# Two attention stages of 16 batches as one chain of 32, a shorter lead-in, and masks of 256 instead of 384 columns

## The chip, the cores and the metric

The kernel runs on one core of a Trainium2 chip. The metric is the device time of one execution in microseconds (us). Engines are TensorE (PE; its weight loads are shown apart as PEld), VectorE (DVE), ScalarE (ACT), GpSimd (POOL) and the DMA queue that SyncE issues to (SP).

## The reference

The input is 16 batches of 256 tokens with 128 features. Four residual blocks follow each other: a gated linear attention, an FFN block (attention of 16 heads without a mask over all 256 tokens, then a mixture of 8 experts), a causal attention with position bias, and the same FFN block with the same weights again. Cut to what the change touches:

```python
def _L0_attn_b_ref(x, Wq, bq, Wk, bk, Wv, bv, Wo, bo):          # stage "b"
    scores = jnp.einsum('bhqd,bhkd->bhqk', q, k) / math.sqrt(D) + bias[None]
    scores = jnp.where(causal[None, None], scores, -jnp.inf)
    probs = jax.nn.softmax(scores, axis=-1)
    out = jnp.einsum('bhqk,bhkd->bhqd', probs, v).transpose(0, 2, 1, 3).reshape(B, S, E)
    return out @ Wo.T + bo
...
def _msa(x, w_qkv, w_proj):                                      # stages "f1" and "f2"
    attn = jax.nn.softmax(jnp.einsum('bhnd,bhmd->bhnm', q, k) * (1.0 / np.sqrt(DK)), axis=-1)
    y = jnp.einsum('bhnm,bhmd->bhnd', attn, v)
    return y.transpose(0, 2, 1, 3).reshape(b, n, d) @ w_proj
...
x = x + attn_a(_layernorm(x))
x = x + ffn(_layernorm(x))     # f1, then experts
x = x + attn_b(_layernorm(x))  # b
x = x + ffn(_layernorm(x))     # f2, then experts
```

## The kernel before

The program runs its stages one after another: linear attention, attention f1, experts, attention b, attention f2, experts. The three attention stages share one set of functions (`attn_vector`, `attn_gpsimd`, `attn_scalar`, `attn_tensor`, `attn_sync`, one for each engine), which are called per stage with the name of the stage ("f1", "b" or "f2").

In a stage, a batch is normalised (`norm_0` statistics, `aggregate`, POOL's `rstd`, `norm_1`; an f batch has a second norm: `norm_1_stats`, `norm_2`), turned and projected on TensorE (`project_in` L1134, `project` L1147 to L1153), read back (`heads_out`), split by POOL into bf16 parts (`split_qk` L901 to L910), sent by SP to DRAM (`parts_out`, ten DMAs) and read back as stacked rows of all heads (`stack_in`, four DMAs) into one of four slots (`RING`). With `AHEAD` = 3 this happens three batches ahead of the batch whose output is made.

Scores are computed twice. The first time (`scores_0`, `scores_1`, L1179 to L1186, banks ps0 and ps1) is only for the row maxima (`row_max`, L703 or L707 on VectorE). POOL splits the maxima (`split_max`), TensorE turns them (L1207), ScalarE copies them (L1057) and SP writes them into the slot as three more rows (`max_rows`, L1393). The second time the scores come transposed with the maximum already subtracted (`scores_t_0`, `scores_t_1`, L1190 to L1195, banks ps2 and ps3), and ScalarE takes the exponential (`probs`, L1068). `values` (L1221, L1225) multiplies with the values, `output` (L1240) turns the result, VectorE divides (`normalize`), and TensorE projects it (`attended` L1247, `project_out` L1254).

A `step` is one batch: 16 heads, and in each head the scores for the maxima of the head that lies `LEAD` = 9 heads ahead (mostly of the next batch) beside the transposed scores of this head. Odd and even heads lie on opposite halves of the array's rows, so the two kinds run side by side. Other work is tied to a head number: the projection of a later batch to heads 0 and 2, `output` of the batch before to head 5, the turned maxima to head 11. Every engine runs its own instructions in the order in which the code writes them, and semaphores keep the engines apart. `passes` runs the lead-in (`prologue`: three batches projected, a fourth normalised, then all maxima of batch 0 and nine of batch 1), 16 steps (the middle ones in a loop), and `finish`.

In stage b the scores of a head take 384 columns of a bank: three blocks of 128, since queries of the first half see only keys of the first half. Ahead of the scores, `mask` (L1174) writes -1e30 above the diagonal with a matmul of all 384 columns, whose middle block is zeros, and the scores are added to it. Before b and before f2, `stack_rows` (L1347, L1348) writes constant rows (position bias or zeros) into all four slots: 16 DMAs.

Of the kernel before, what the change touches and what calls it, by code (L numbers as in the profile page):

```python
# [8 lines left out]
BF16 = mybir.dt.bfloat16  # L9
# [57 lines left out]
def build(nc, io):  # L67
    with ExitStack() as ctx:
# [18 lines left out]
        later_k = sb("later_k", [P, CAUSAL], BF16)  # L87
        later_q = sb("later_q", [P, CAUSAL], BF16)
# [513 lines left out]
        def passes(eng, off, prologue, step, finish):  # L602

            n = len(RING)
            prologue(off)
            for j in range(3):
                step(off + j, j, j, j, 2, True, True)
            with eng.Fori(0, B // n - 2) as i:
                for j in range(3, n + 3):
                    step(i * n + (off + j), i * n + j, j % n, 3, 2, True, True)  # L610
            for j in range(B - 2 * n + 3, B):
                step(off + j, j, j % n, 3, min(B - 1 - j, 2), j + AHEAD < B, j + AHEAD + 1 < B)
            finish(off + B - 1, B - 1, (B - 1) % n)

        def coming_scores(p, r, h, nxt):
            n, head = divmod(h + LEAD, AH)
            return (p + 1 + n, (r + 1 + n) % 4, head) if n < nxt else None
# [19 lines left out]
        def attn_vector(dve, run):  # L637
# [27 lines left out]
            def norm_0(p, j, r):  # L665
                stats(p, 0, tokens(j))
# [44 lines left out]
            def row_max_end(p, r):  # L711
                if not ffn:
                    dve.wait_ge(S["mx"].sem, S["mx"].at(p, AH))
                    m3, nm = a_m3s[r % 2].rearrange("p (h c) -> p h c", c=3), a_nms[r % 2]
                    nc.vector.tensor_copy(nm[:, 0:AH], m3[:, :, 0]).then_inc(S["nm"].sem, 1)
                    nc.vector.tensor_tensor(nm[:, AH:], m3[:, :, 1], m3[:, :, 2], ALU.min).then_inc(S["nm"].sem, 1)
# [77 lines left out]
            def prologue(p):  # L794
                for n in range(AHEAD):
                    if run == "b" and n in CHUNKS:
                        dve.wait_ge(back[CHUNKS.index(n)], 16)
                    norm_0(p + n, n, n)
                    aggregate(p + n, 0)
                    norm_1(p + n, n, n)  # L800
                    norm_1_stats(p + n, n, n)
                    if ffn:
                        aggregate(p + n, 1)
                    norm_2(p + n, n, n)
                    heads_out(p + n, n, n)
                norm_0(p + AHEAD, AHEAD, AHEAD)
                aggregate(p + AHEAD, 0)
                norm_1(p + AHEAD, AHEAD, AHEAD)
                norm_1_stats(p + AHEAD, AHEAD, AHEAD)
                if ffn:  # L810
                    aggregate(p + AHEAD, 1)
                norm_2(p + AHEAD, AHEAD, AHEAD)
# [3 lines left out]
                for h in range(AH):  # L816
                    row_max(p, 0, h)
                row_max_end(p, 0)
                for h in range(LEAD):
                    row_max(p + 1, 1, h)  # L820

            def step(p, j, r, prev, nxt, ahead, more):
                coming = (p + AHEAD, j + AHEAD, (r + AHEAD) % 4)
                after = (p + AHEAD + 1, j + AHEAD + 1, r)
                for h in range(AH):
                    due = coming_scores(p, r, h, nxt)
                    if due:
                        row_max(*due)
                        if due[2] == AH - 1:
                            row_max_end(due[0], due[1])  # L830
                    if more and h == 0:
                        norm_0(*after)
                    if more and h == 1:
                        aggregate(p + AHEAD + 1, 0)
                    if ffn and prev > 1:
                        routed(h, p - 2, prev > 2, (r + 1) % 2)
                    if ahead and h == 3:
                        heads_out(*coming)
                    if prev and h == 6:
                        normalize(p - 1)  # L840
                    if prev and h == 9:
                        residual(p - 1, j - 1, (r - 1) % 4)
                    if prev and ffn and h == 10:
                        aggregate(p - 1, 2)
                    if more and h == 11:
                        norm_1(*after)
                        norm_1_stats(*after)
                    if prev and ffn and h == 12:
                        norm_y(p - 1)
                    if more and ffn and h == 12:  # L850
                        aggregate(p + AHEAD + 1, 1)
                    if more and h == 14:
                        norm_2(*after)

            def finish(p, j, r):
                if ffn:
                    for h in range(4):
                        routed(h, p - 1, True, r % 2)
                normalize(p)
                residual(p, j, r)  # L860
                if ffn:
# [955 lines left out]
```

## Time and profile before

| | |
|---|---|
| median of three timed runs | 2023.9 us (2012.5 to 2026.64) |
| the profiled execution | 2014.74 us, span 2012.9 us |
| busy: PE, DVE, ACT, POOL | 1601.7 (80%), 1125.5 (56%), 719.1 (36%), 579.1 (29%) us |
| mean granted TensorE clock | 0.822 of 2.4 GHz |
| chain that ended last, by engine | PE 64%, DVE 14%, issue 8%, POOL 6% |

The page cuts the span into 40 slices of 50.3 us. Linear attention takes about the first eleven, f1 runs from 552 us to 950, the first experts to 1090, b to 1475, f2 from there to 1875, and the second experts to the end. "Issue" in a chain is time in which the engine waited for nothing that the profile shows; a granted clock of 0.5 is 1.2 GHz and 1.0 is 2.4 GHz.

### The profile page before, as it was taken

How to read it: one execution, taken by the hardware profiler on the slowest of the kernel's cores; microseconds unless marked ns; L12 is line 12 of the kernel's file. 1: busy time of each engine (PE TensorE's matmuls, PEld its weight loads, DVE VectorE, ACT ScalarE, POOL GpSimd, SP SyncE). 2: the span in 40 equal slices, each digit the busy share in tenths (PEclk: the TensorE clock that was granted, in tenths of full speed). 3: DMA queues.
4: the chain of work that ended last, by engine and by line, in shares of the span. 5: the costliest groups of instructions: out<-in, count | busy, mean ns of one | idle time of the engine just before them, and what ended most of it. 6: DMA issues, size and time to landing. Idle time of an engine off the chain costs nothing.

```text
span 2012.9 us, 39617 instructions
## 1 busy us (share of the span) xinstructions
PE 1601.7 (80%) x11828; PEld 1000.5 (50%) x11829; DVE 1125.5 (56%) x3020; ACT 719.1 (36%) x1476; POOL 579.1 (29%) x1059
## 2 busy tenths in 40 slices
PE   3889889898626888887497799999945887888498
PEld 2677767777512444444375244444422444444276
DVE  2665665666426877773243465565425777775243
ACT  0111111111003655564242044454512565565143
POOL 1010000100032455542243222222022454553234
PEclk9767677676667998897698599999966898898599
DMA  6000000000041333430223333333122333331122
GB/s 187 1 0 0 0 0 0 0 0 0 0 104 44 87 87 90 90 81 18 65 79 103 79 81 82 79 81 73 27 63 59 81 92 86 84 91 39 48 79 58
DMA packets 125168, 116.66 MB, mean 58 GB/s; under 512 B 17255, under 2 KB 107885, under 8 KB 125028
## 3 DMA queue, kind: packets, MB, share of 16 engines
q1 hardware_dynamic: 119396, 102.34, 22.2%
q0 software_dynamic: 5632, 12.63, 1.8%
q8 instruction: 66, 1.08, 0.2%
q14 instruction: 74, 0.61, 0.1%
HBM read 61.13 MB, written 53.65 MB: 57 GB/s over the span
## 4 chain that ended last, share of the span: by engine, by line
PE 64%; DVE 14%; issue 8%; POOL 6%; SPq 3%; ACT 3%; DMA 1%; DVEq 0%; POOLq 0%; ACTq 0%
PE ps L1174 5%; PE ps L500 5%; PE ps L1221 5%; PE ps L1486 4%; PE ps L1500 3%; PE ps L1225 3%; PE ps L1179 3%; PE ps L1240 2%; PE ps L495 2%; PE ps L1186 2%; DVE a_nm L703 2%; PE ps L1147 2%; DVE g_e L703 2%; PE ps L1491 2%; PE ps L1181 2%
## 5 line engine op out<-in xcount | busy, mean ns | idle before, releaser
L1068 ACT ACTIVATE a_P<-ps 128x512 f32<-128x512 f32 (+1 forms) x384 | 215.3, 565 | 257.3 <-PE ps L1195 249.6
L703 DVE TENSOR_REDUCE a_nm<-ps 128x2 f32<-128x512 f32 x256 | 167.9, 682 | 68.5 <-PE ps L1186 65.1
L707 DVE TENSOR_REDUCE g_e<-ps 128x3 f32<-128x384 f32 x256 | 139.2, 555 | 110.6 <-PE ps L1186 104.0
L703 DVE TENSOR_REDUCE g_e<-ps 128x2 f32<-128x512 f32 x256 | 168.6, 681 | 55.6 <-PE ps L1186 54.0
L1179 PE MATMUL ps<-a_ks,a_qs 54*128 54x256 bf16 x384 | 107.9, 304 | 99.1 <-DVE a_nm L703 61.2
L1190 PE MATMUL ps<-a_qs,a_ks 57*128 57x256 bf16 x576 | 162.8, 290 | 2.5 <-ACT a_P L1068 1.2
L1186 PE MATMUL ps<-a_ks,a_qs 54*128 54x256 bf16 x576 | 160.6, 300 | 0.0
L1195 PE MATMUL ps<-a_qs,a_ks 57*128 57x256 bf16 (+1 forms) x576 | 148.9, 265 | 0.0
L1179 PEld LDWEIGHTS ps<-a_ks,a_qs 54*128 54x128 bf16 x384 | 35.4, 95 | 184.9 <-DVE a_nm L703 94.8
L890 POOL TENSOR_SCALAR a_ve<-a_mv 128x2 f32<-128x2 f32 x112 | 24.7, 220 | 347.0 <-DVE a_mv L650 346.9
L414 POOL TENSOR_SCALAR g_sv<-g_ss 128x8 f32<-128x8 f32 x16 | 3.2, 198 | 351.6 <-DVE g_ss L346 351.6
L879 POOL DMA_INDIRECT row_sorted<-a_row,a_pr x64 | 65.6, 1025 | 126.0 <-DVE a_pr L635 116.2
L500 PE MATMUL ps<-g_xnT,g_wc 128*128 128x256 f32 x384 | 97.8, 416 | 0.0
L1174 PE MATMUL ps<-later_k,identb 128*128 128x384 bf16 x256 | 90.1, 354 | 8.9 <-DVE g_e L707 8.5
L1068 ACT ACTIVATE g_rt<-ps 128x512 f32<-128x512 f32 (+1 forms) x96 | 53.9, 562 | 117.1 <-PE ps L1195 117.0
L500 PEld LDWEIGHTS ps<-g_xnT,g_wc 128*128 128x128 f32 x384 | 84.0, 219 | 22.4 <-issue 9.7
L1486 PE MATMUL ps<-m_w,g_o 128*128 x160 | 87.9, 632 | 1.7 <-issue 1.0
L893 POOL TENSOR_TENSOR a_rs<-a_ve,neg_half 128x2 f32<-128x2 f32 x112 | 82.4, 735 | 21.0 <-POOL a_ve L890 21.0
L1174 PE MATMUL ps<-later_q,identb 128*128 128x384 bf16 x256 | 84.3, 329 | 1.7 <-ACT a_P L1068 0.6
L1532 ACT ACTIVATE g_o<-ps,a_colsf 128x128 f32<-128x128 f32 x80 | 36.6, 458 | 115.0 <-PE ps L1478 114.8
L1073 ACT COPY g_A<-ps 128x512 f32<-128x512 f32 x96 | 55.9, 583 | 47.8 <-PE ps L1225 47.6
L1563 DVE COPY g_ek<-ps 128x512 f32<-128x512 f32 x40 | 27.7, 691 | 76.9 <-PE ps L1491 73.8
(306 smaller groups left out, 4714.2 us busy)
## 6 DMA issues: line engine op xcount, KB each, us to landing
qk_parts<-a_pt SPq DMA_DIRECT2D x192, 96.0 KB, 2.3
qk_parts<-a_pt SPq DMA_DIRECT2D x288, 64.0 KB, 2.1
a_qs<-qk_parts SPq DMA_DIRECT2D x72, 192.0 KB, 3.7
a_ks<-qk_parts SPq DMA_DIRECT2D x72, 192.0 KB, 4.3
g_A<-row_sorted SPq DMA_DIRECT2D x40, 128.5 KB
g_B<-row_sorted SPq DMA_DIRECT2D x40, 128.5 KB, 2.1
g_wc<-qk_parts SPq DMA_DIRECT2D x24, 192.0 KB, 4.0
g_cw<-qk_parts SPq DMA_DIRECT2D x24, 192.0 KB, 4.4
```

Source lines behind the costliest of these rows:

```text
L500: ins = nc.tensor.matmul(out, g_wc[:, (n * KS + s) * P:(n * KS + s + 1) * P], g_xnT[:, s:s + T], start=(s == 0), stop=(s == KS - 1))
L703: nc.vector.tensor_reduce(a_nms[r % 2].rearrange("p (t h) -> p t h", t=TB)[:, :, slot(h)], ps[h % 2][:].rearrange("p (t c) -> p t c", t=TB ...
L707: nc.vector.tensor_reduce(a_m3s[r % 2][:, 3 * slot(h):3 * slot(h) + 3], ps[h % 2][:, 0:CAUSAL].rearrange("p (t c) -> p t c", c=P), AXX, AL ...
L893: nc.gpsimd.tensor_tensor(a_rs[li][:], a_ve[li][:], neg_half[:, 0:TB], ALU.pow).then_inc(S[f"rstd{li}"].sem, 1)
L1068: nc.scalar.activation(a_P[h % NP][:, 0:W], ps[2 + h % 2][:, 0:W], ACT.Exp).then_inc(S["PT"].sem, 1)
L1174: nc.tensor.matmul(out[:, 0:CAUSAL], identb[:], later[:], start=True, stop=False)
L1179: nc.tensor.matmul(out[:, 0:T], q[:, 0:P], kk, start=True, stop=True)
L1186: nc.tensor.matmul(out[:, cols], q[:, P:T], kk, start=ffn, stop=True).then_inc(S["S"].sem, 1)
L1190: nc.tensor.matmul(out[:, 0:T], kk[:, 0:P], q, start=ffn, stop=ffn)
L1195: nc.tensor.matmul(out[:, last[0]], kk[:, P:T], last[1], start=ffn, stop=True).then_inc(S["ST"].sem, 1)
L1221: nc.tensor.matmul(bank[col:col + VA, c:c + T], va[:, 0, h, :], a_P[h % NP][:, 0:T], start=True, stop=not ffn)
L1486: nc.tensor.matmul(ps[r][:], m_zT[r], m_w1[:, bass.ds(e * HID, HID)], start=True, stop=True).then_inc(M["h"].sem, 1)
```

## The change

Stages b and f2 become one chain: the functions of a stage are returned by name (`vector_work`, `tensor_work` and so on), and `passes` walks over 32 batches and asks `near(q)` which stage the batch q places ahead or behind belongs to. There is no `finish` of b and no lead-in of f2. f1 is a chain of one stage. SP rewrites the constant rows of a slot (`slot_rows`) when the first four batches of f2 come to it.

The lead-in of f1 and of b prepares two batches instead of three ahead of the maxima; the third batch and the fourth batch's norms stand between the maxima of batch 0.

In b the order of the three score blocks becomes: second-half queries with first-half keys (no mask, started by its own matmul), then the two diagonal blocks. `mask` covers these two alone. The matmul of 256 columns in `scores_1` is cut into two of 128, and so is that of the transposed scores.

```diff
+        def passes(eng, chain, prologue, step, finish):
...
+            prologue(chain[0], RUN[chain[0]])
+            for c, run in enumerate(chain):
+                for j in range(3):
+                    fixed(c, j)
+                with eng.Fori(0, B // n - 2) as i:
+                    for j in range(3, n + 3):
+                        step(lambda q: (run, i * n + (RUN[run] + j + q), i * n + (j + q), (j + q) % n), 3, 4)
+                for j in range(B - 2 * n + 3, B):
+                    fixed(c, j)
+            finish(chain[-1], RUN[chain[-1]] + B - 1, B - 1, (B - 1) % n)
...
             def mask(out, later):
                 if not ffn:
-                    nc.tensor.matmul(out[:, 0:CAUSAL], identb[:], later[:], start=True, stop=False)
+                    nc.tensor.matmul(out[:, P:CAUSAL], identb[:], later[:], start=True, stop=False)
...
-                    nc.tensor.matmul(out[:, 0:P], q[:, 0:P], kk[:, 0:P], start=False, stop=False)
+                    nc.tensor.matmul(out[:, T:CAUSAL], q[:, 0:P], kk[:, 0:P], start=False, stop=False)
...
-                cols = slice(T, 2 * T) if ffn else slice(P, CAUSAL)
-                nc.tensor.matmul(out[:, cols], q[:, P:T], kk, start=ffn, stop=True).then_inc(S["S"].sem, 1)
...
+                nc.tensor.matmul(out[:, P:T], q[:, P:T], kk[:, P:T], start=False, stop=True)
+                nc.tensor.matmul(out[:, 0:P], q[:, P:T], kk[:, 0:P], start=True, stop=True).then_inc(S["S"].sem, 1)
...
+            def prologue(run, p):
+                do = work[run]
...
+                do["rstd"](p + 1, 1, 1, 1)
+                do["keep_xn"](p + 1, 1, 1)
+                do["rstd"](p + 2, 2, 2, 0)
+                do["split_qk"](p + 1, 1, 1)
...
-            def step(p, j, r, prev, nxt, ahead, more):
-                if ahead:
-                    parts_out(p + AHEAD, (r + AHEAD) % 4)
-                if nxt:
+            def step(near, before, left):
+                run, p, _, r = near(0)
+                if left >= AHEAD:
+                    coming_run, coming, j, _ = near(AHEAD)
+                    parts_out(coming, (r + AHEAD) % 4)
+                    if coming_run == "f2" and isinstance(j, int) and j < len(RING):
+                        sp.wait_ge(stacked_const, 16 * 4 * (2 * len(RING) + j))
+                        slot_rows(sp, "f", j)
+                if left:
                     max_rows(p + 1, (r + 1) % 4)
...
-            attn_vector(dve, "b")
-            dve.wait_ge(common["x"].sem, common["x"].at(2 * B, 0))
-            attn_vector(dve, "f2")
+            attn_vector(dve, ("b", "f2"))
```

How the order moves on three engines, one row for each instruction, with the semaphores that it waits for. First TensorE in a head of a middle step of b, before. ps0 takes the scores for the maxima, ps3 the transposed ones; identb is the mask's weight.

```order
L1174 MATMUL ps0<-later_k,identb 128x384 [waits a_mx]
L1170 REGISTER_ALU
L1174 MATMUL ps3<-later_q,identb 128x384 [waits a_PT]
L1181 MATMUL ps0<-a_ks1,a_qs1 128x128
L1190 MATMUL ps3<-a_qs0,a_ks0 128x256
L1186 MATMUL ps0<-a_ks1,a_qs1 128x256
L1195 MATMUL ps3<-a_qs0,a_ks0 128x128
```

A head of a middle step after the change (g_wc and g_cw are the fourth slot's rows):

```order
L1238 MATMUL ps0<-later_k,identb 128x256 [waits a_mx]
L1238 MATMUL ps3<-later_q,identb 128x256 [waits a_PT]
L1245 MATMUL ps0<-g_cw,g_wc 128x128
L1260 MATMUL ps3<-a_qs1,a_ks1 128x128
L1252 MATMUL ps0<-g_cw,g_wc 128x128
L1253 MATMUL ps0<-g_cw,g_wc 128x128
L1267 MATMUL ps3<-a_qs1,a_ks1 128x128
L1268 MATMUL ps3<-a_qs1,a_ks1 128x128
```

Both masks lose 128 columns; L1186 has become L1252 and L1253, and what L1190 and L1195 did is now in L1260, L1267 and L1268. L1267 stands behind L1253, where L1190 stood alone with all its columns.

VectorE in the lead-in of f1, before: the norms of the fourth batch (a_st, a_mv, a_h) and then the row maxima of batch 0 (TENSOR_REDUCE from ps0 and ps1).

```order
L644 BN_STATS a_st0<-x 128x6 x2
L650 BN_AGGR a_mv0<-a_st0 128x2 [waits a_st0]
L650 BN_AGGR a_mv0<-a_st0 128x2
L656 TENSOR_SCALAR g_e<-x,a_mv0,a_rs0 128x128 [waits a_mv0,a_rstd0,f_xk]
...
L656 TENSOR_SCALAR a_h<-g_e,a_mv1,a_rs1 128x128 [waits f_mv1,f_rstd1,a_hT]
L656 TENSOR_SCALAR a_h<-g_e,a_mv1,a_rs1 128x128
L703 TENSOR_REDUCE a_nm<-ps0 128x2 [waits a_S]
L703 TENSOR_REDUCE a_nm<-ps1 128x2 [waits a_S]
L703 TENSOR_REDUCE a_nm<-ps0 128x2 [waits a_S]
```

After, from the first maximum on; the norms are those of the third batch:

```order
L713 TENSOR_REDUCE a_nm<-ps0 128x2 [waits a_S]
L652 BN_STATS a_st0<-x 128x6 x2
L713 TENSOR_REDUCE a_nm<-ps1 128x2 [waits a_S]
L658 BN_AGGR a_mv0<-a_st0 128x2 [waits a_st0]
L658 BN_AGGR a_mv0<-a_st0 128x2
L713 TENSOR_REDUCE a_nm<-ps0 128x2 [waits a_S]
L664 TENSOR_SCALAR g_e<-x,a_mv0,a_rs0 128x128 [waits a_mv0,a_rstd0,f_xk]
L664 TENSOR_SCALAR g_e<-x,a_mv0,a_rs0 128x128
L652 BN_STATS a_st1<-g_e 128x6 [waits a_xn]
L652 BN_STATS a_st1<-g_e 128x6
L713 TENSOR_REDUCE a_nm<-ps1 128x2 [waits a_S]
```

The maxima start two batches earlier, and pieces of the norms of the third and fourth batch stand between them.

SP's queue in the step of b's batch 13, before: the maxima of batches 14 and 15 follow each other, then come the constant rows for f2.

```order
L1393 DMA a_qs2<-a_mT 3x8x256 [waits a_mTs]
L1393 DMA a_qs2<-a_mT 3x8x256
L1393 DMA g_wc<-a_mT 3x8x256 [waits a_mTs]
L1393 DMA g_wc<-a_mT 3x8x256
L1347 DMA a_qs0<-in_c_qrows_f_dram 6x2048 [waits a_ST]
```

After, in the same step, from the last two parts of f2's batch 0 on (a_pt):

```order
L1483 DMA qk_parts0<-a_pt 64x2x256 [waits a_p2]
L1483 DMA qk_parts0<-a_pt 64x2x256
L1454 DMA a_qs0<-in_c_qrows_f_dram 6x2048 [waits stacked_const]
L1455 DMA a_ks0<-in_c_krows_f_dram 9x2048
L1454 DMA a_qs0<-in_c_qrows_f_dram 6x2048
L1455 DMA a_ks0<-in_c_krows_f_dram 9x2048
L1502 DMA a_qs2<-a_mT 3x8x256 [waits a_mTs]
L1502 DMA a_qs2<-a_mT 3x8x256
L1497 DMA a_qs0<-qk_parts0 48x2048 [waits stacked_const,a_parts_out,a_stack]
```

The parts of f2's batch 0 and the constant rows of its slot now stand ahead of the maxima of b's batch 14.

## Rows read from the trace of the kernel before

**Rows 1.** Busy time by stretch: start:end, length, busy of each engine (count), clock, DMA.

```profile
core 0: us, PE busy (x) PEld busy (x) DVE busy (x) ACT busy (x) POOL busy (x), PEclk, DMA share, GB/s
552.60:621.20 68.60, 20.66 (x84) 10.24 (x86) 26.00 (x73) 5.02 (x13) 19.99 (x35) 0.57 0.35 77
1090.20:1147.60 57.40, 35.48 (x121) 15.93 (x121) 22.16 (x60) 2.77 (x5) 15.17 (x24) 0.50 0.49 116
1180.00:1430.00 250.00, 247.12 (x2345) 120.22 (x2346) 143.16 (x374) 116.72 (x253) 59.40 (x115) 1.00 0.36 77
1467.90:1543.30 75.40, 25.04 (x121) 13.04 (x120) 27.56 (x78) 6.58 (x17) 19.95 (x35) 0.57 0.33 70
1570.00:1820.00 250.00, 205.73 (x1977) 109.71 (x1975) 189.61 (x604) 145.80 (x293) 129.09 (x262) 0.90 0.39 89
```

**Rows 2.** Chain of waits, 1405 to 1600 us: start, duration, engine, tile, line.

```profile
1404.99 1.02 PE ps L1240 x8
1422.98 1.02 PE ps L1240 x8
...
1569.69 1.02 PE ps L1240 x8
1590.27 1.02 PE ps L1240 x8
```

**Rows 3.** Timeline of two middle steps of b: start, duration, engine, line, operation.

```profile
1300.98 1.09 PE L1240 MATMUL ps<-ident,g_A 128*128 128x128 f32 x8
...
1321.78 1.09 PE L1240 MATMUL ps<-ident,g_A 128*128 128x128 f32 x8
```

**Rows 4.** Timeline of SP at the end of b, first of 16 such rows.

```profile
1467.95 0.29 SPq L1347 DMA_DIRECT2D a_qs<-in_c_qrows_f_dram  x1
```

**Rows 5.** SP's waits, 1180 to 1430 us: total, times, longest.

```profile
SPq L1393 <- ACT a_mT L1057: 25.2, 12, 2.5
```

**Rows 6.** Chain of waits in the lead-in of f1.

```profile
581.04 0.20 POOL a_ve L890
...
582.24 0.61 DVE g_e L656 x2
...
587.23 1.22 PE ps L1147 x2
...
594.38 0.20 POOL a_ve L890
...
599.12 1.21 DVE a_nm L703 x2
```

**Rows 7.** Chain of waits in the lead-in of b.

```profile
1112.13 0.20 POOL a_ve L890
...
1122.52 0.20 POOL a_ve L890
...
1124.24 0.48 DVE g_e L707
```

**Rows 8.** Timeline of one head in a middle step of b.

```profile
1302.60 0.34 PE L1174 MATMUL ps<-later_k,identb 128*128 128x384 bf16 x1
...
1302.70 0.56 DVE L707 TENSOR_REDUCE g_e<-ps 128x3 f32<-128x384 f32 x1 [1.17 <-PE ps L1186]
1302.77 0.33 PE L1174 MATMUL ps<-later_q,identb 128*128 128x384 bf16 x1
...
1303.03 0.23 PE L1181 MATMUL ps<-a_ks,a_qs 54*128 54x128 bf16 x1
...
1303.04 0.10 PEld L1186 LDWEIGHTS ps<-a_ks,a_qs 54*128 54x128 bf16 x1
...
1303.10 0.27 PE L1186 MATMUL ps<-a_ks,a_qs 54*128 54x256 bf16 x1
...
1303.32 0.34 PE L1174 MATMUL ps<-later_k,identb 128*128 128x384 bf16 x1
```

**Rows 9.** Timeline around the end of a middle step of b.

```profile
1309.32 0.29 PE L1207 MATMUL ps<-identb,a_mp 128*48 128x128 bf16 x2
...
1310.38 1.58 SPq L1393 DMA_DIRECT2D a_qs<-a_mT  x2
...
1313.36 0.32 PE L1174 MATMUL ps<-later_q,identb 128*128 128x384 bf16 x1
```

More of the change, by code:

```diff
@@ L869, in dispatch, with finish @@
+            def finish(run, p, j, r):
+                do = work[run]
+                for h in range(4):
+                    do["routed"](p - 1, j - 1, r - 1, h)
+                do["normalize"](p, j, r)
+                do["residual"](p, j, r)
+                do["aggregate"](p, j, r, 2)
+                do["norm_y"](p, j, r)
+                for h in range(4):
+                    do["routed"](p, j, r, h)
+            passes(dve, chain, prologue, step, finish)
         def dispatch(pool, S, p, r):
@@ L1283, in prologue, with attn_tensor @@
+        def attn_tensor(pe, chain):
+            work = {run: tensor_work(pe, run, chain) for run in chain}
+            def prologue(run, p):
+                do = work[run]
+                for n in range(2):
+                    do["project_in"](p + n, n, n)
+                    do["project"](p + n, n, n)
                 for h in range(0, AH, 2):
+                    if h == 6:
+                        do["project_in"](p + 2, 2, 2)
+                    if h == 8:
+                        do["project"](p + 2, 2, 2)
@@ L1291, in prologue @@
                 for h in range(LEAD):
                     if h == LEAD_MAX:
-                        max_rows(p)
-                    scores_ready(p + 1, h)
-                    mask(ps[h % 2], later_k)
-                    scores_0(h, 1)
-                    scores_1(h, 1)
-            def step(p, j, r, prev, nxt, ahead, more):
-                last_out = {AT_OUT: output, AT_ATTENDED: attended, AT_PROJECT: project_out, AT_Z: turn_z}
+                        do["max_rows"](p, 0, 0)
+                    do["scores_ready"](p + 1, 1, 1, h)
@@ L1301, in step, with do @@
+                    do["mask_k"](p + 1, 1, 1, h)
+                    do["scores_0"](p + 1, 1, 1, h)
+                    do["scores_1"](p + 1, 1, 1, h)
+            def step(near, before, left):
+                def do(q, name, *more):
+                    run, p, j, r = near(q)
+                    work[run][name](p, j, r, *more)
                 for h in range(AH):
-                    due = coming_scores(p, r, h, nxt)
+                    n, head = divmod(h + LEAD, AH)
+                    due = n < min(left, 2)
@@ L1339, in stack_rows, with finish @@
+            def finish(run, p, j, r):
+                do = work[run]
+                do["values"](p, j, r, AH - 4)
+                do["output"](p, j, r)
+                do["attended"](p, j, r)
+                do["project_out"](p, j, r)
+                do["turn_z"](p, j, r)
+                do["logits"](p, j, r)
+            passes(pe, chain, prologue, step, finish)
         def stack_rows(sp, run):
```

501 lines of the change are left out of this document (269 added, 232 removed).

## The prediction

> **What bounds the kernel now.** I read the page first (engines, the 40 slices, the chain), then a table of busy time by stretch, then the chain of waits around each place that the diff touches, then the timeline of one masked head. The stretches differ [rows 1]. In the middle of the masked stage "b" TensorE is busy 247 of 250 us at full clock (1.00), so there its time is the time. In the middle of f2 it is busy 206 of 250 and nothing in the diff touches its work. The lead-ins are the opposite: in the 75.4 us from the last transposed scores of b (1467.9) to the first of f2 (1543.3) TensorE works 25.0 us at a granted clock of 0.57 (mostly the lower level, 1.2 GHz), and the lead-ins of f1 and b look alike. There the kernel waits for a chain of small dependent pieces.
>
> **Seam between b and f2.** I count it from one row to its twin: the eight transposes of the attended output (L1240) come once per step, always in the sixth head. They start at 1404.99 in the step of b's batch 12 and at 1569.69 in the second step of f2 [rows 2], 164.7 us for five steps (batches 13, 14, 15 of b, 0 and 1 of f2). Chained, five steps follow each other without drain and lead-in. Their price lies between a b step without projection, 18.0 (1404.99 to 1422.98), and a whole b step, 20.8 [rows 3]; a whole f2 step is 20.6 (1569.69 to 1590.27). The last two steps of b now compute scores of f2, which have no mask matmul ahead of them, and the first two steps of f2 have no routing of an earlier f2 batch, so I take 19.6, in the middle: 98, which saves 66.7. The work of the old lead-in is not free, it is what makes these five steps full ones.
>
> SP gets four more DMAs in each of four steps (the constant rows of a slot, 0.29 us of issue each [rows 4], 1.2 together), and they stand ahead of the copy of the maxima. The cover is SP's own wait for those maxima: 25.2 us in 12 steps, 2.1 a step [rows 5]. So nothing is added; with no cover it would be 4 x 1.2 = 5. Ends: 5 x 18.0 gives -74.7, 5 x 20.8 plus 5 gives -55.7.
>
> **Lead-in of f1.** Each batch is a serial chain: POOL's first step for the third batch begins at 581.04 and for the fourth at 594.38, 13.3 us apart, and the first row maximum waits until 599.12 because VectorE's norms of the third and fourth batch stand ahead of it [rows 6]. The new order puts them between the maxima of batch 0. At most that saves 13.3 + 4.7 = 18.0. Given back is what now sits inside the 16 maxima: two norms of 0.61 for each of two batches on VectorE (2.4, and their statistics besides), the third projection on TensorE (1.22 for its first half, about 3 for all, an estimate from that row), and waits for POOL, whose split of batch 1 now stands behind the first step for batch 2, which needs a statistic that VectorE takes only after the first maximum. I put these at 8 and take -10; ends 0 and -18.
>
> **Lead-in of b.** Same move, smaller batches: 10.4 us from the third to the fourth (1112.13 to 1122.52), 1.7 more to the first maximum [rows 7]. At most -12.1. POOL's split of batch 1 waits in the same way, heads_out of batch 2 now stands between two maxima, and SP sends the maxima of batch 0 only after the rows of batch 2. I take -5; ends 0 and -12.
>
> **Masks.** One masked head takes 0.72 us start to start [rows 8]: mask for the scores, 0.17 later the mask for the transposed ones, 0.26 later the first score matmul, 0.29 later the next head. A mask of 384 columns streams in 0.17, so 256 take 0.113 and the two masks save 0.113 a head. Added are two matmuls of 128 columns; the columns of scores in each half of the array stay 384, because the old 256-column matmul is cut in two. But the second half of the cut stands in TensorE's queue ahead of the other side's next matmul, which used to start at once. If starts keep the queue's order, that side ends one 128-column matmul later; L1181 has 128 columns and the next matmul of its half starts 0.07 after it (1303.03 to 1303.10). Net -0.05 a head.
>
> How much of it reaches the step's end is set by a second chain. From the transposes of the maxima in head 11 (1309.32) over ScalarE's copy and SP's two DMAs (1310.38) to the mask of the next step's first transposed head (1313.36) go 4.0 us [rows 9], and at present TensorE arrives there just as the rows land. So only the eleven heads ahead count: 11 x 0.05 = 0.55 a step, over the twelve b steps outside the seam -6.6. VectorE's release is as tight: the reduction that started at 1302.70 ends at 1303.26 and the next mask starts 0.06 later. Ends: -0.113 in eleven heads is -15. At the other end every weight load of an added matmul lies open: the load between two matmuls on the same half (L1186) is 0.10, twice that less 0.113 is +0.09 in 16 heads, +1.4 a step, +17.
>
> The Trainium skill ("TensorE: Matmul & The Clock Gate", Part 3, on what overlaps) says that a weight load overlaps a running matmul only where the row groups differ, which would speak against cutting one matmul into two on the same half. The rows speak the other way: the load of L1186 at 1303.04 lies wholly beside L1181 on the same half, and its matmul starts 0.07 after L1181 started. By the page's rule the masks would cost +17 instead of giving 6.6.
>
> **Sum**, on the profiled execution's own 2014.7 (span 2012.9 and 1.8 around it): 66.7 + 10 + 5 + 6.6 = 88.3 less, 1926. The three timed runs lie at 2012.5 to 2026.6, their median 9.2 above the profiled one; I put the forecast a little above the sum, at 1930.
>
> **Rivals.**
> - *The masks give all their columns.* Then the second cut matmul holds nobody up. Speaks for it: the two halves run side by side in rows 8; against: the maxima's chain and VectorE's release, both tied already. -15 instead of -6.6: 1922.
> - *The masks cost.* Each added weight load lies open, +1.4 a step. Against it is the load in rows 8, for it the short 128-column matmuls that leave little to hide behind. +17 instead of -6.6 and three seam steps 1.4 longer: 1930 + 28 = 1958. It is what the rule above would do here.
> - *The seam does not close.* Steps of both kinds meet in strict queues: POOL's splits, the norms of f2 on VectorE behind b's maxima, ScalarE taking over heads_out. If each of the five steps waits 5 us, they take 124 and save 40: 1957. Against it: in f2's own steps the same neighbours run at 20.6. It would also be the case in which the chain does not do what it says.
> - *Not faster.* The place is the same cut: a matmul that starts a new accumulation beside one that continues, and waits until the array is empty, as the first score matmul does after a mask (0.26 from start to start in rows 8). Two such waits a head are +0.52 - 0.113 = 0.41, in 256 heads 104 us, against 82 from the seam and the lead-ins: 2014.7 - 82 + 104 = 2037. It decides from 82 / 256 = 0.32 us a head. Against it: L1181 and L1186 already follow each other without that wait.
>
> **How the numbers follow.** Forecast 1930: 0.60. All columns 0.13, masks cost 0.13, seam not closed 0.11, not faster 0.03. About one per cent is what a measurement of this kernel can tell from no change. All cases but the last lie far below 2024 - 1%, so faster has 0.96, same 0.01, slower 0.03. Forecast's own bounds (seam -74.7 to -55.7, lead-ins -30 to 0, masks -15 to -6.6) do not meet all at one end; I take 1905 at the lower end, and at the upper end 1960, which takes in both cases at 1957 and 1958. Left out are the far case and the lower tail.
>
> **What the profile after would show.** Seam: the eight output transposes in the step of b's batch 12 and those in f2's second step about 98 us apart in start, and no stretch of granted clock near 0.5 between. SP: its wait for the copied maxima still above zero in the four steps with slot rows. Masks: a head at about 0.67 us start to start; at 0.61 the first rival, at 0.8 the second, above 1.0 the last. Lead-ins: the first exponential of f1 about 10 us earlier after the first statistic than now, that of b about 5. The forecast is wrong if one of the five steps shows TensorE waiting several us for POOL or VectorE, or if b's steps are longer than 20.8.

## The result and the profile after

The changed kernel takes 1943.9 us (median of four runs, 1943.7 to 1944.5) where the kernel before, run beside it, takes 2025.3 (2012.5 to 2031.7): a ratio of 0.959, 95% interval 0.956 to 0.962. The profiled execution has a span of 1941.9 us; 1.9 lie around it. The page of the changed kernel:

```profile
span 1941.9 us, 40698 instructions
PE 1583.4 (82%) x12340; PEld 1020.1 (53%) x12341; DVE 1124.9 (58%) x3020; ACT 713.9 (37%) x1476; POOL 578.5 (30%) x1059
PEclk9677676767656989897689669999989988989599
...
q8 instruction: 78, 1.28, 0.3%
```

Busy times have hardly moved; what went is time in which nothing ran. But in b, where [rows 1] have a granted clock of 1.00 over 250 us, TensorE now runs at half clock (0.5) from 1283.7 to 1290.5, from 1420.2 to 1430.5 and from 1447.6 to 1457.8; in the clock row of the page that is no more than the 8 of the 30th slice. To find where the 71.0 us between the two spans (2012.9 and 1941.9) went, I cut both by the same rows: the first statistic of a stage, the first output transposes (L1240 before, L1314 now), the output transposes of the step of b's batch 12 and of f2's second step, and the first matmul of the experts. The difference is the time after less the time before; the forecast is the prediction's term for it. All times in us:

| stretch | before | after | difference | forecast |
|---|---|---|---|---|
| f1, first statistic to first output | 95.4 | 83.1 | -12.3 | -10 |
| f1, first output to first experts | 339.6 | 345.0 | +5.4 | 0 |
| b, first statistic to first output | 85.9 | 85.7 | -0.2 | -5 |
| b, eleven steps from there | 228.7 | 225.6 | -3.1 | -6.1 |
| seam, five steps | 164.7 | 103.1 | -61.6 | -66.7 |
| f2, second output to second experts | 341.0 | 341.0 | 0 | 0 |

The rest moves by under 1 us. The chain of the changed kernel in the seam, where [rows 2] stood before:

```profile
1395.25 1.02 PE ps L1314 x8
...
1414.15 1.02 PE ps L1314 x8
...
1437.54 1.03 PE ps L1314 x8
...
1460.99 1.02 PE ps L1314 x8
...
1479.44 1.02 PE ps L1314 x8
...
1498.37 1.02 PE ps L1314 x8
```

Five steps of 18.9, 23.4, 23.5, 18.5 and 18.9. Three are shorter than the 19.6 forecast for each, two are almost 4 longer. The table of stretches, of the first four of them, says what those two have in common (columns: stretch; length, then busy time of PE, PEld, DVE, ACT, POOL; granted clock, DMA share, GB/s):

```profile
1395.20:1414.10 18.90, 18.12 (x227) 10.25 (x223) 12.59 (x37) 10.11 (x24) 6.51 (x13) 1.00 0.41 87
1414.10:1437.50 23.40, 21.98 (x227) 11.58 (x223) 13.01 (x35) 10.42 (x25) 6.69 (x13) 0.78 0.34 75
1437.50:1460.90 23.40, 21.29 (x196) 11.30 (x192) 14.70 (x35) 10.50 (x25) 6.68 (x13) 0.78 0.34 75
1460.90:1479.40 18.50, 16.39 (x183) 9.00 (x179) 13.40 (x34) 10.74 (x25) 6.62 (x13) 1.00 0.43 95
```

The first two rows hold the same 227 matmuls, yet PE's busy time is 3.9 us longer in the second, at a granted clock of 0.78 instead of 1.00. What came ahead of it is in the timeline of all engines (start, length, engine, line; in brackets the idle time before):

```profile
1416.29 0.17 DVE L725 COPY a_nm<-g_e 128x16 f32<-128x16 f32 x1
...
1416.32 1.16 POOL L939 TENSOR_TENSOR a_pt<-a_r,a_pt 128x512 bf16<-128x512 f32 x1 [0.18 <-POOL a_pt L936]
...
1416.37 1.14 DVE L726 TENSOR_TENSOR a_nm<-g_e 128x16 f32<-128x16 f32 x1
...
1418.26 0.44 PE L1321 MATMUL ps<-ident,a_at 128*128 128x128 f32 x2 [1.28 <-DVE a_at L736]
```

L726, an operation on 16 columns, takes 1.14 us, and ends 0.03 after POOL's subtraction (L939). Everything VectorE has to do for `attended` (L1321) waits behind it, and TensorE stands idle for 1.28 us, where it is 0.42 in an ordinary step of b (1273.12). The granted clock drops at 1420.2 and is back at 1430.5. At 1439.77, 23.4 us later, L726 takes 1.14 again, TensorE is idle for 1.30, and the clock is at half from 1447.6 to 1457.8. In every other step L726 takes 0.17:

```profile
L726 DVE TENSOR_TENSOR a_nm<-g_e x8: 165/166/1140, 1128.4 to 1416.4; 128x16 f32<-128x16 f32 x8
L726 DVE TENSOR_TENSOR g_e<-g_e x8: 165/168/1140, 1154.3 to 1439.8; 128x16 f32<-128x16 f32 x8
```

(Shortest, median and longest in ns; the two tiles alternate from batch to batch.) In an ordinary step of b it passes just ahead of POOL: 1272.21 against 1272.44. In the two long steps the coming batch is one of f2, whose heads ScalarE and not VectorE takes over. POOL's split is released by ScalarE and begins 0.74 ahead of the step's output transposes (1413.41 against 1414.15); in an ordinary step VectorE releases it, 0.26 ahead (1269.54 against 1269.80).

A second place that the forecast did not have: the step of b from 1269.8 to 1294.9 takes 25.1 us, the other ten up to the seam 20.0 to 20.1. TensorE's rows there and the stretches around them:

```profile
1281.12 0.22 PE L1268 MATMUL ps<-a_qs,a_ks 57*128 57x128 bf16 x1
1283.96 0.39 PE L1238 MATMUL ps<-later_k,identb 128*128 128x256 bf16 x1 [2.62 <-issue]
```
```profile
1277.40:1281.30 3.90, 3.90 (x58) 1.92 (x56) 3.03 (x7) 2.93 (x7) 0.00 (x0) 1.00 0.19 47
1281.30:1284.00 2.70, 0.08 (x3) 0.05 (x1) 0.59 (x2) 0.49 (x2) 0.00 (x0) 0.95 0.66 168
1284.00:1290.50 6.50, 6.50 (x46) 3.57 (x47) 2.22 (x7) 2.43 (x5) 0.94 (x2) 0.50 0.32 55
```

"Issue" means that no wait is shown; it is the place where the loop over four steps jumps back. Half clock follows here too (0.50 in the third row). The third place is b's first step, from SP's rows, ScalarE's and PE's:

```profile
1130.96 0.36 ACT L1107 COPY a_mT<-ps 48x256 bf16<-48x256 bf16 x1 [16.71 <-PE ps L1280]
```
```profile
1133.42 0.31 SPq L1497 DMA_DIRECT2D a_qs<-qk_parts  x1
...
1135.17 1.62 SPq L1502 DMA_DIRECT2D a_qs<-a_mT  x2
```
```profile
1139.71 0.40 PE L1238 MATMUL ps<-later_q,identb 128*128 128x256 bf16 x1 [3.90 <-DMA a_qs<-a_mT]
```

The turned maxima of batch 0 are ready at 1131.3, but SP still has to write batch 2 out, wait until it lands and stack it; it sends them at 1135.17. TensorE, with nothing left that does not need them, waits 3.9 us. So b's first exponential comes only 1.6 us earlier after the first statistic than before (56.8 for 58.4), and TensorE then works 13.4 us at half clock (to 1154.0), before 5.1 (1148.6 to 1153.7).

### The profile page after: what moved, and what is told of

Same layout as the page of the kernel before. It is cut to its first block, busy times and chain, and to the rows that moved or that the text cites. A ratio compares the mean times of both kernels' runs of the same rounds, so it can differ in the third digit from the quotient of the medians.

```text
span 1941.9 us, 40698 instructions
## 1 busy us (share of the span) xinstructions
PE 1583.4 (82%) x12340; PEld 1020.1 (53%) x12341; DVE 1124.9 (58%) x3020; ACT 713.9 (37%) x1476; POOL 578.5 (30%) x1059
## 3 DMA queue, kind: packets, MB, share of 16 engines
q8 instruction: 78, 1.28, 0.3%
## 4 chain that ended last, share of the span: by engine, by line
PE 44%; DVE 11%; issue 7%; SPq 3%; DMA 3%; POOL 2%; ACT 1%; DVEq 0%; POOLq 0%; ACTq 0%
PE ps L1294 5%; PE ps L1600 4%; PE ps L1614 3%; PE ps L1298 3%; PE ps L1243 3%; PE ps L1238 3%; PE ps L1314 3%; DVE g_e L713 2%; PE ps L1211 2%; DVE a_nm L713 2%; PE ps L1328 2%; PE ps L1605 2%; PE ps L1250 2%; PE ps L1245 1%; PE ps L1212 1%
## 5 line engine op out<-in xcount | busy, mean ns | idle before, releaser
L1243 PE MATMUL ps<-a_ks,a_qs 54*128 54x256 bf16 x384 | 108.4, 298 | 76.8 <-DVE a_nm L713 38.4
L919 POOL TENSOR_SCALAR a_ve<-a_mv 128x2 f32<-128x2 f32 x112 | 24.6, 219 | 385.8 <-DVE a_mv L658 380.3
L1258 PE MATMUL ps<-a_qs,a_ks 57*128 57x256 bf16 x384 | 108.6, 294 | 2.4 <-ACT a_P L1118 1.2
L1250 PE MATMUL ps<-a_ks,a_qs 54*128 54x256 bf16 x384 | 108.1, 297 | 0.0
L1265 PE MATMUL ps<-a_qs,a_ks 57*128 57x256 bf16 x384 | 107.2, 290 | 0.0
L1238 PE MATMUL ps<-later_k,identb 128*128 128x256 bf16 x256 | 76.6, 301 | 19.8 <-DMA a_ks<-qk_parts 7.9
L1238 PE MATMUL ps<-later_q,identb 128*128 128x256 bf16 x256 | 73.4, 287 | 8.4 <-DMA a_qs<-a_mT 5.2
```

What stands on the lines that cost most here:

```text
L1238: nc.tensor.matmul(out[:, P:CAUSAL], identb[:], later[:], start=True, stop=False)
L1243: nc.tensor.matmul(out[:, 0:T], q[:, 0:P], kk, start=True, stop=True)
L1250: nc.tensor.matmul(out[:, T:2 * T], q[:, P:T], kk, start=True, stop=True).then_inc(S["S"].sem, 1)
L1258: nc.tensor.matmul(out[:, 0:T], kk[:, 0:P], q, start=True, stop=True)
L1265: nc.tensor.matmul(out[:, T:2 * T], kk[:, P:T], q, start=True, stop=True).then_inc(S["ST"].sem, 1)
```

## The experiments

Nine kernels; each differs from the changed kernel by the edit shown. Line numbers are those of the changed kernel. Their stretches, cut as above (us):

| kernel | f1 to 1st output | f1 rest | b to 1st output | b, 11 steps | seam | f2 rest | median time |
|---|---|---|---|---|---|---|---|
| changed kernel | 83.1 | 345.0 | 85.7 | 225.6 | 103.1 | 341.0 | 1943.9 |
| no_chain | 82.8 | 346.0 | 85.3 | 225.8 | 154.9 | 341.1 | 1996.7 |
| three_ahead | 95.3 | 335.4 | 84.5 | 225.8 | 99.6 | 348.0 | 1954.4 |
| old_masks | 82.6 | 341.7 | 87.2 | 228.7 | 102.9 | 340.3 | 1946.9 |
| straight_b | 83.2 | 345.7 | 86.4 | 220.0 | 105.8 | 350.7 | 1947.3 |
| maxima_first | 82.9 | 341.4 | 81.5 | 224.6 | 106.8 | 340.3 | 1937.0 |
| one_input | 84.4 | 335.6 | 84.3 | 225.8 | 96.0 | 344.5 | 1931.8 |
| pool_order | 84.3 | 339.5 | 86.1 | 225.4 | 94.5 | 353.1 | 1940.6 |
| all_three | 83.0 | 347.0 | 81.8 | 220.1 | 95.4 | 345.4 | 1925.1 |
| pool_all | 83.0 | 341.8 | 79.3 | 220.2 | 95.7 | 350.7 | 1926.8 |

One column must be read first. In f1 after the first output all these kernels, and the one before, run the same instructions, and yet it takes 335.4 to 347.0. The granted clock of that stretch goes with it: 0.87 in the two shortest (three_ahead and one_input), 0.84 in the changed kernel, 0.83 in the longest (all_three), while VectorE's busy time stays at 224 to 225. The rows are those of one_input and all_three:

```profile
636.20:971.80 335.60, 255.08 (x2425) 137.52 (x2421) 224.31 (x753) 178.67 (x358) 154.69 (x318) 0.87 0.32 75
```
```profile
635.30:982.30 347.00, 268.37 (x2424) 143.59 (x2420) 224.56 (x753) 178.72 (x358) 154.72 (x318) 0.83 0.31 73
```

The same holds for f2 (340.3 at 0.85 to 353.1 at 0.81). So the time moves by some 10 us without any edit in those stages, and an edit is judged by its own stretch. Even there kernels with the same code differ: b up to its first output takes 84.3 to 86.4 in the five that share its lead-in and its masks with the changed kernel (no_chain, straight_b, one_input, pool_order and itself).

**no_chain**: the chain undone.

```diff
-            attn_tensor(pe, ("b", "f2"))
+            attn_tensor(pe, ("b",))
+            attn_tensor(pe, ("f2",))
```

(and so for each engine; SP writes the constant rows of all four slots in between.)

> b and f2 become chains of their own again (finish of b, 16 DMAs of constant rows, lead-in of f2); masks and the shorter lead-in stay, f2 has it too now. Theory: the five steps of the seam go from 103.1 to 164.7 less about 10 for f2's shorter lead-in, about 155; the time is 1943.9 + 52 = 1996. The two 23.4 us steps should be gone, since POOL has no split to do in b's last three steps. Rival: most of what the chain gave is the shorter lead-in of f2 in disguise; then the five steps take 130 or less and the time is 1971 or less.

Seam 154.9, median 1996.7. The theory's numbers; the rival (a lead-in in disguise, 130) falls. The 9.8 less than 164.7 are left for f2's shorter lead-in and the masks of b's last steps. No L726 is long here, as the theory says, and the step of 25 us at the loop's jump is still there (25.2).

**three_ahead**: the old lead-ins.

```diff
-                for n in range(2):
+                for n in range(AHEAD):
                     do["norm_0"](p + n, n, n)
...
                     do["norm_2"](p + n, n, n)
-                for n in range(2):
                     do["heads_out"](p + n, n, n)
```

> The shorter lead-in alone is undone: f1 and b prepare three batches and normalise a fourth ahead of all maxima, as in the kernel before. From the first statistic to the first output f1 takes 83.1 us in the changed kernel and 95.4 in the one before, b 85.7 and 85.9. Theory: f1 goes back to 95.4 (+12.3), b stays (what the earlier maxima gave is lost behind SP's stacking of batch 2), so 1943.9 + 12 = 1956. Rival 'clock': the 5 us that f1 lost in its last steps (345.0 from first output to the experts, 339.6 before) belong to the shorter lead-in; then they come back and the time is 1951. Rival 'b counts': b gets longer too, by 5, and the time is 1961.

f1 goes back to 95.3, b does not (84.5, if anything shorter): b's earlier maxima gave nothing. f1's later steps are 9.6 shorter here, but at a granted clock of 0.87; one_input has the short lead-in and the same 335.6, so they don't belong to the lead-in. Of the two rivals neither is borne out. Both collisions of L726 are here too; behind the first the clock stays at 1.00 and the step takes 19.8 (`attended` is L1306 there):

```profile
1418.27 0.44 PE L1306 MATMUL ps<-ident,a_at 128*128 128x128 f32 x2 [1.28 <-DVE a_at L736]
```

**old_masks**: 384 columns, two matmuls of scores a side, old order of blocks.

```diff
-                    nc.tensor.matmul(out[:, P:CAUSAL], identb[:], later[:], start=True, stop=False)
+                    nc.tensor.matmul(out[:, 0:CAUSAL], identb[:], later[:], start=True, stop=False)
...
-                nc.tensor.matmul(out[:, P:T], q[:, P:T], kk[:, P:T], start=False, stop=True)
-                nc.tensor.matmul(out[:, 0:P], q[:, P:T], kk[:, 0:P], start=True, stop=True)
+                nc.tensor.matmul(out[:, P:CAUSAL], q[:, P:T], kk, start=False, stop=True)
```

> The masks alone are undone: 384 columns again, blocks of scores in the old order, two matmuls of scores per side instead of three; chain and shorter lead-in stay. The trace of the changed kernel has b steps of 20.05 (20.79 before) and one of 25.1 at the loop's jump back. Theory 'code': the eight TensorE instructions of a head instead of six no longer let the loop's four steps stay loaded, so with the old masks the 25.1 us step is gone and the instruction queue moves nothing in the second round of the loop; the eleven steps up to the seam take 228.7 as in the kernel before (225.6 now), and the time is 1943.9 + 3 = 1947, some 2 more for the rest of b. Rival 'chain': the jump stalls because of the code of the chain, not of the masks; then the 25 us step stays and the eleven steps take 233, time 1952 or more.

Steps of 20.8, none of 25, eleven in 228.7. The long step goes with the masks while the chain stays, and in no_chain it stays while the chain goes. In the second round of the loop the instruction queue q8 moves nothing, as before; in the changed kernel it moves eight packets of 16 KB between 1282 and 1365, and the pages count 66, 66 and 78 in all (before, old_masks, changed). From the answer for that stretch of the changed kernel (packets, MB, share of 16 engines):

```profile
q8 instruction: 8, 0.13, 0.7%
```

Unexpected: L726 is never long here, but the copy ahead of it is, in the two steps that were long in the changed kernel (here 20.5 and 24.9), again beside POOL's subtraction (1438.46):

```profile
1438.64 1.00 DVE L725 COPY g_e<-g_e 128x16 f32<-128x16 f32 x1
1439.56 0.17 DVE L726 TENSOR_TENSOR g_e<-g_e 128x16 f32<-128x16 f32 x1
```

**straight_b**: b without a loop.

```diff
-                for j in range(3):
+                for j in range(B if run == "b" else 3):
                     fixed(c, j)
+                if run == "b":
+                    continue
```

> All 16 steps of b are written out, without a loop; instructions and their order are the same. Theory 'code': the 25.1 us step of b (1269.8 to 1294.9) begins with 2.62 us in which TensorE stands idle and waits for nothing shown, at the jump back of the loop, followed by half clock from 1283.7 to 1290.5. In the kernel before, the instruction queue moved no packet between 1280.2 and 1377.6 (the second round of the loop), in the changed one nine. Without the jump that step should take 20.1 and the time should be 1943.9 - 5 = 1939. Rival 'fetch anyway': code that is written out has to be read as well and stalls at other places, 1944 or more. Rival 'data': the gap belongs to that batch and stays, 1944.

Eleven steps in 220.0, each 20.0 to 20.2: -5.6, as the theory says, and in none of them does TensorE wait for "issue". The median (1947.3, expected 1939) does not show it, since the seam (105.8, both collisions) and f2 (350.7 at 0.82) were long in this kernel.

**maxima_first**: SP's order in the lead-in.

```diff
                 for n in range(AHEAD):
                     parts_out(p + n, n)
+                    if n == 2:
+                        max_rows(p, 0)
                     stack_in(p + n, n)
-                max_rows(p, 0)
```

> In the lead-ins SP sends the maxima of batch 0 ahead of the stacking of batch 2 (four DMAs and the wait for the ten before them). Theory 'SP order': in b the turned maxima are there at 1131.3, SP issues them at 1135.17 behind that stacking, and TensorE waits 3.9 us from 1135.81; so b's first exponential should come 3 to 4 us earlier after the first statistic (56.8 us now, 58.4 in the kernel before), f1's hardly (57.7 now). Time 1941 to 1940. Rival 'clock': b's first step runs at half clock until 1154.0 in the changed kernel and until 1153.7 in the kernel before, wherever its first exponential stands; if that end depends on uninterrupted work of TensorE, a shorter wait brings full clock forward too and gives more than 4 us (1938 or less); if it does not move, nothing is won (1944).

From the first statistic of b to its first exponential 52.6 instead of 56.8, to the first output 81.5 instead of 85.7: -4.2 each, f1 unchanged. SP now issues the maxima ahead of the stacking:

```profile
1129.25 1.62 SPq L1502 DMA_DIRECT2D a_qs<-a_mT  x2
1131.13 0.33 SPq L1497 DMA_DIRECT2D a_qs<-qk_parts  x1
```

Full clock came forward too, to 56.8 us after the first statistic (1137.8) from 70.1, but was lost again from 1154.8 to 1158.3. The 4.2 is the wait and not the clock. From the first statistic to the first exponential both kernels run the same matmuls at half clock throughout; what went is idle time (first the changed kernel, then maxima_first):

```profile
1083.87:1140.62 56.75, 33.79 (x153) 18.12 (x154) 22.35 (x61) 2.77 (x6) 15.21 (x24) 0.50 0.50 117
```
```profile
1080.97:1133.57 52.60, 33.59 (x153) 18.01 (x154) 22.33 (x61) 2.77 (x6) 15.24 (x24) 0.50 0.50 119
```

From there to the first output both take 28.9: the earlier full clock gave nothing on balance here, where TensorE waits 1.98 for the maxima of batch 1 (until 1153.0) ahead of the stretch at half clock. The median (1937.0) cannot tell theory and rival apart, as the later steps of f1 were 3.6 shorter and the seam 3.7 longer. The other two kernels with this edit (below) lie at 81.8 and 79.3; the five named above at 84.3 to 86.4.

**one_input**: the minimum with one operand.

```diff
-                    nc.vector.tensor_tensor(nm[:, AH:], m3[:, :, 0], m3[:, :, 1], ALU.min)
+                    nc.vector.tensor_reduce(nm[:, AH:], m3[:, :, 0:2], AXX, ALU.min)
```

> One instruction changes: the minimum over the two key halves of the second-half maxima on VectorE (L726) is a reduction with one operand instead of an operation on two. Theory 'shared access': in the two long steps of the seam (23.4 us, 1414.1 and 1437.5) L726 took 1.14 us instead of 0.17 and ended with POOL's subtraction of two SBUF operands (L939, 1.16 us), which started 0.05 us ahead of it; TensorE then stood idle for 1.28 us instead of 0.35, and its granted clock fell from 1.00 to 0.50 for 10.3 us. With one operand L726 should stay below 0.2, no half clock should follow, both steps should take about 18.9, the five seam steps about 94 instead of 103.1, and the time should be about 1935 instead of 1943.9. Rival 'full queues': these two steps hold work of b and of f2 and are simply longer; then both stay at 23.4 and the time at 1944 (2 either way). Third case: the reduction waits for POOL as well, L726 near 1.1 again, 1944.

```profile
1404.41 1.15 POOL L939 TENSOR_TENSOR a_pt<-a_r,a_pt 128x512 bf16<-128x512 f32 x1 [0.18 <-POOL a_pt L936]
```
```profile
1404.46 0.18 DVE L726 TENSOR_REDUCE a_nm<-g_e 128x16 f32<-128x32 f32 x1
```

With POOL's subtraction running since 0.05 us, as in the changed kernel, the reduction takes 0.18. No half clock in the two steps (18.9 and 19.2 us), seam 96.0; in the step behind them 6.8 us of half clock (from 1449.1) have come instead, and it takes 20.2. But the copy L725 starts only 0.04 us ahead of POOL here (1404.37); behind it, it would have been held, by old_masks. This edit is right by a narrow margin.

**pool_order**: the collision removed from the other side.

```diff
                     do(AHEAD, "split_qk")
+                late = left >= AHEAD and near(AHEAD)[0] != near(0)[0]
+                if left >= AHEAD and not late:
+                    do(AHEAD, "split_end")
                 if left:
                     do(1, "split_max")
+                if late:
+                    do(AHEAD, "split_end")
```

> The changed kernel with one edit: in the three steps of b in which a batch of f2 comes, POOL does the last subtraction of the split (L939, 1.16 us) behind the split of the maxima instead of ahead of it, so it cannot run while VectorE ends the maxima. VectorE's instructions stay as they are, with two operands in L726. Theory 'shared access': L725 and L726 take 0.17 each, TensorE's idle time there is 0.35 us instead of 1.28, and the five seam steps take 96 as with the one-operand minimum (95.96) instead of 103.1; time 1936 (5 either way, as f1 and f2 differ from run to run by that much). Rival 'form': what helped was the reduction in itself, and it would have been held too if it had come a little later; then L726 still shows 1.1 us in the seam, five steps 100 or more, 1944. If the maxima of the coming batch are late instead (SP issues the last two DMAs of the split some 2 us later), a wait of TensorE for a_mT shows at the next step's first transposed head.

```profile
L726 DVE TENSOR_TENSOR a_nm<-g_e x8: 164/168/172, 1122.8 to 1411.0; 128x16 f32<-128x16 f32 x8
L726 DVE TENSOR_TENSOR g_e<-g_e x8: 166/168/174, 1149.0 to 1429.8; 128x16 f32<-128x16 f32 x8
```

With its two operands L726 never takes more than 0.174 now, and the seam takes 94.5. The rival falls: the form is the same, and only POOL has moved. The median is 1940.6 because f2 ran at 0.81 (353.1).

**all_three** (one_input, straight_b, maxima_first) and **pool_all** (pool_order, straight_b, maxima_first):

> The changed kernel with the three edits together: minimum with one operand, b written out without a loop, maxima of batch 0 ahead of the stacking of batch 2. By the stretches of the single edits: seam 103.1 to 96.0, eleven steps of b 225.6 to 220.0, b from first statistic to first output 85.7 to 81.5: 7.1 + 5.6 + 4.2 = 17 less than 1943.9, 1927. What TensorE's granted clock does in f1 and f2 has moved these stages by up to 9 us from one run to the next (f1 from first statistic to the experts: 420.0 to 428.9 in kernels that are the same there), so 1918 to 1936. If the edits are worth less together, the seam or b's steps in this trace show it.

> POOL's order as in the run before it, together with b written out without a loop and the maxima of batch 0 ahead of the stacking of batch 2. By the single stretches: seam 96, eleven steps of b 220.0, b from first statistic to first output 81.5; 1943.9 - 17 = 1927, the same as the version with the one-operand minimum (1925.1), within 5. If POOL's order costs something that the one-operand minimum does not, the seam is above 96 and the time above 1932.

1925.1 (ratio to before 0.951, interval 0.947 to 0.956) and 1926.8 (0.951, 0.948 to 0.955): the stretches add up, and both medians lie 17 to 19 us below the changed kernel's. Of the two, pool_all does not hang on 0.04 us.

## Why the prediction came out as it did

The forecast of 1930 was 14 below the time, inside the range. The two large terms held in kind; several steps did not. Between the spans the kernel gained 71.0 of the 88.3 that were added up. It lost 8.6 in the seam to the two collisions and what followed them (103.1 for 94.5), 5.4 by the clock in f1, 5.0 at the loop's jump and 4.8 in the lead-in of b; the undisturbed seam steps, the heads and the lead-in of f1 gained 3.5, 2.0 and 2.3 more than forecast. That the errors of both signs left no more than 17 is partly luck. Two sums were off by little: five steps of 24.6 are 123 and not 124, so that rival stood at 1955, and 0.07 less 0.113 is -0.043 a head, 5.7 in place of 6.6.

**Seam.** It gave 61.6 of the 66.7. By no_chain 51.8 of them are the chain's; 9.8 would have come without it, from the shorter lead-in that f2 would have had and from the masks. The step taken as 19.6 is 18.3 to 19.2 in pool_order, where no collision disturbs it, 94.5 for five instead of 98. Wrong was the evidence I gave against a wait, "in f2's own steps the same neighbours run at 20.6": f2 has no L725 and L726. The collision costs 0.93 by itself (three_ahead, first time: TensorE idle for 1.28, the step 19.8, clock still 1.00) and 4.5 where half clock follows (changed kernel). Of the signs that I had named for a miss, a granted clock near 0.5 appeared in the seam, TensorE waited for VectorE, though 1.3 us and not several, and one step of b was longer than 20.8 (the 25.1 at the loop's jump). The cover for SP's four more DMAs held: SP waited for the maxima in all five steps, 6.5 us in sum (total, times, longest).

```profile
SPq L1502 <- ACT a_mT L1107: 6.5, 5, 3.2
```

**Lead-in of f1.** -12.3 for -10: mis-sized by 2.3, and three_ahead takes it back (95.3). The first exponential comes 11.5 earlier after the first statistic (57.7 for 69.2). The +5.4 after it is granted clock (0.84 for 0.86), of which the sum had nothing.

**Lead-in of b.** -0.2 for -5. The step that failed is the last of the list: "SP sends the maxima of batch 0 only after the rows of batch 2". I had seen it and priced it inside the 7 given back (12.1 at most, less the 5 taken). With the maxima sent first, the first exponential and the first output come 4.2 earlier (maxima_first). My sign, a first exponential 5 us earlier, missed too: it was 1.6.

**Masks.** A b step is 0.74 shorter (20.79 to 20.05), not 0.55. The step "that side ends one 128-column matmul later" is wrong, as the timeline of two heads shows:

```profile
1316.49 0.28 PE L1238 MATMUL ps<-later_k,identb 128*128 128x256 bf16 x1
...
1316.60 0.56 DVE L717 TENSOR_REDUCE g_e<-ps 128x3 f32<-128x384 f32 x1 [0.96 <-PE ps L1253]
...
1316.82 0.23 PE L1245 MATMUL ps<-a_ks,a_qs 54*128 54x128 bf16 x1
1316.82 0.23 PE L1260 MATMUL ps<-a_qs,a_ks 57*128 57x128 bf16 x1
...
1316.88 0.22 PE L1252 MATMUL ps<-a_ks,a_qs 54*128 54x128 bf16 x1
1316.88 0.09 PEld L1253 LDWEIGHTS ps<-a_ks,a_qs 54*128 54x128 bf16 x1
1316.89 0.22 PE L1267 MATMUL ps<-a_qs,a_ks 57*128 57x128 bf16 x1
...
1316.94 0.22 PE L1253 MATMUL ps<-a_ks,a_qs 54*128 54x128 bf16 x1
...
1317.21 0.10 PEld L1238 LDWEIGHTS ps<-later_k,identb 128*128 128x128 bf16 x1 [0.22 <-DVE g_e L717]
```

L1267 starts 0.01 after L1252 and beside it, and 0.05 ahead of L1253, which stands before it in the queue; so it does in all 69 heads recorded between 1180 and 1265 us. So TensorE's starts on the two halves do not keep the order that the code writes, which the step had supposed, and the cut holds nobody up. A head that nothing holds takes 0.59 to 0.60, the size of the first rival, and every second one waits for VectorE's reduction (0.56) and takes 0.72. The time that the heads average, 0.66, is near my 0.67, for another reason. The load of L1253 lies wholly beside L1252 on the same half, so the second rival's +1.4 a step is not paid. The Trainium skill's rule ("TensorE: Matmul & The Clock Gate", Part 3), by which a load overlaps a running matmul only where the row groups differ, does not hold in this trace.

**What had no term.** The masks' two more matmuls a head made the loop's code longer. In the changed kernel the jump back found TensorE idle for 2.6 us, half clock followed, and one step took 5.0 more: together the eleven steps gave 3.1 where the shorter heads were worth 11 x 0.74 = 8.1. old_masks and straight_b both take the long step away. Four steps of the loop's body are 1691 recorded instructions of TensorE in the kernel before (1196.9 to 1280.1) and 1947 in the changed one (1189.5 to 1269.8). That it is the size alone was not tried apart from the masks. The Trainium skill ("Runtime: NRT & Kernel Launch", "Instruction fetch mechanics") says that TensorE's instruction memory is 128 KiB or 2048 instructions, that it is refilled in blocks of 16 KiB, and that a taken branch to a target outside the current two pages waits for a DMA. The trace agrees with the blocks, as each packet of q8 in b is 16 KB, but not with the two pages of 256 instructions: the kernel before jumps back over its 1691 and no packet moves. The 1947 are near 2048 but below it, so where the limit lies stays open.

The rival "the seam does not close" (five steps that wait 5 us each) came in part: two steps that were 4.5 longer.

## What to carry to other kernels

When a step is chained to a neighbour of another kind, compare when VectorE's short instructions start against POOL's long ones, not only the lengths of the queues: here 0.05 us decided between 0.17 and 1.14. Waits of 1.3 and 2.6 us on a TensorE that otherwise ran almost without a gap cost 4.5 and 5.0 us here, so a short stall can be worth removing. Count the instructions of a loop's body before adding to it, and send what the next step waits for ahead of what is only needed later.

## What the runs showed of the hardware

- POOL holds VectorE off. A subtraction of two SBUF operands on POOL (1.16 us) held back a two-operand VectorE instruction of 16 columns (1.14 instead of 0.17) and a plain fp32 copy (1.00 in old_masks; 0.80 in the changed kernel, where it started 0.38 behind POOL), but not a reduction with one operand (0.18). POOL's subtraction itself takes 1.15 to 1.17 in all these kernels, so the other direction is not shown. The Trainium skill ("GPSIMD Engine Reference", "Specifications") names this: the SBUF interfaces are shared, with contention for VectorE's instructions with two SBUF inputs or in a 2-port mode. The trace agrees for the first; that the copy ran in such a mode no row shows.

```profile
1153.17 1.15 POOL L939 TENSOR_TENSOR a_pt<-a_r,a_pt 128x512 bf16<-128x512 f32 x1 [0.18 <-POOL a_pt L936]
```
```profile
1153.55 0.80 DVE L725 COPY g_e<-g_e 128x16 f32<-128x16 f32 x1
```

- In the changed kernel, after full clock for 129.7 us, TensorE idle for 2.62 us was followed by half clock for 6.8 (from 1283.7), and after 129.7 more idle for 1.28 by 10.2 (from 1420.2). The equal lengths are no limit: in pool_all, which has neither stall, full clock lasts 327.7 (from 1137.3). What decides whether half clock follows, and for how long, stays open: in the four kernels that keep both collisions (the changed one, three_ahead, straight_b, maxima_first) TensorE is idle for 1.28 to 1.30 all eight times, yet the first of the two steps takes 23.4, 19.8, 19.8 and 23.7 us and the second 23.5, 21.0, 27.3 and 25.8, with more or less half clock behind it. In f1 and f2 the granted clock goes with up to 13 us between kernels that have the same code there.
